# Toeplitz loads of a two-layer depthwise convolution: one queue against two, and 128 equal partitions for x and out

### What does this kernel compute?

```python
x = x + conv31(_gn(x), weight, padding=15) + bias      # depthwise, (32, 192, 56, 56) fp32
k = _make_kernels(weight_coord, radius, weights)       # 11 x 11 taps per channel from 4 hat functions
x = x + conv11(_gn(x), k, padding=5)                   # depthwise
def _gn(v, G=32, eps=1e-05):                           # groups of 6 channels, over 6*56*56 values
    g = v.reshape(B_, G, C_ // G, H_, W_)
    return ((g - mean(g)) / sqrt(var(g) + eps)).reshape(v.shape)
```

### Which lines change?

Every Toeplitz load takes both parities in one transfer, so a block is four transfers. SyncE issues bands 0 and 1, ScalarE bands 2 and 3, after its other work of an iteration. The tap rows are laid over partitions so that each of 4 transfers stores whole runs of 18 x 46 cells (13 KB) instead of runs of 16 or 30 cells; ScalarE issues them. In the opening ScalarE also issues its bands of blocks 0 and 1 ahead of the first normalisation. x and out are laid out by the host as 128 equal partitions (zeros in the missing rows), so each half is one transfer and the memsets of the last band are gone. The first clearing of acc moves from ScalarE to VectorE, that of block 0 wholly to GpSimd, that of toep2 behind job 1.

```diff
             def load_x(h):
-                for part in range(len(X_PARTS)):
-                    sp.dma_start(raw_part(h, part), dram_part(x, h, part)).then_inc(x_landed[h], 16)
+                sp.dma_start(raw_half(h), dram_half(x, h)).then_inc(x_landed[h], 16)
...
+        def load_toeplitz(queue, m, f, padded, target, landed, bands):
+            for q in bands:
+                (lo, hi), rows = f.windows[q], band_rows(q)
+                first = HB - rows
+                width = (hi - lo) * f.cell
+                src = bass.AP(padded, m * f.padded + (lo - HB * q + f.pad + first) * f.cell,
+                              [[f.cell, rows], [f.period, 2 * f.L], [1, width]])
+                slabs = target[2 * (HB * q + first):2 * HB * (q + 1), :].rearrange("p (k n) -> p k n", n=f.slab)
+                queue.dma_start(slabs[:, :, lo * f.cell:hi * f.cell].bitcast(F32), src).then_inc(landed, 16)
...
+            for k in range(T_RING):
+                sp.wait_ge(padded1_begun, 16 * 5)
+                sp.wait_ge(toep1_zeroed[k], 1 + k)
+                load_first(sp, k, SP_BANDS)
...
                     if is_first(n - 1):
                         if k + T_RING < C:
-                            load_first(k + T_RING)
+                            load_first(sp, k + T_RING, SP_BANDS)
...
-            nc.gpsimd.memset(toep1[:, 0, f1.D * f1.slab:].bitcast(F32), 0.0).then_inc(toep1_sums0_zeroed, 1)
+            nc.gpsimd.memset(toep1[:, 0, :].bitcast(F32), 0.0).then_inc(toep1_zeroed[0], 1)
...
         @block.scalar
...
+            def store_taps1(c0, c1, stored):
+                for half in range(2):
+                    for e in range(2):
+                        at = f1.margin * f1.cell + e * f1.plane + half * HALF_L * f1.period
+                        start = QUARTER * (2 * half + e)
+                        act.dma_start(padded1[c0:c1, at:at + HALF_L * f1.period],
+                                      rows1[start + c0:start + c1].rearrange("p l n -> p (l n)")).then_inc(stored, 16)
...
+            store_taps1(0, T_RING, padded1_begun)
             act.wait_ge(bufs_zeroed, 1)
-            nc.scalar.activation(acc[rows].rearrange("p k n -> p (k n)"), xt[rows, AT_EVEN * B:AT_EVEN * B + 1].to_broadcast([B, 8 * BANK]),
-                                 ACT.Copy).then_inc(acc_zeroed, 1)
...
+            clear_block1(0)
+            act.wait_ge(padded1_begun, 16 * 5)
+            act.wait_ge(toep1_zeroed[0], 1)
+            load_first(act, 0, ACT_BANDS)
+            store_taps1(T_RING, C, padded1_stored)
+            clear_block1(1)
+            act.wait_ge(toep1_zeroed[1], 2)
+            load_first(act, 1, ACT_BANDS)
             root(0)
...
+            def reload(n):
+                if n > 0:
+                    act.wait_ge(conv_done, n)
+                    k = ordinal(n - 1)
+                    if is_first(n - 1):
+                        if n == 1:
+                            act.wait_ge(padded1_stored, 16 * 4)
+                        if k + T_RING < C:
+                            load_first(act, k + T_RING, ACT_BANDS)
...
+                    elif next_in_block(k) is not None:
+                        load_second(act, next_in_block(k), ACT_BANDS)
...
             for n in range(len(JOBS)):
                 copy_middle(n)
...
+                reload(n)
...
         @block.vector
...
+            nc.vector.memset(acc[B * (BANDS - 1):P].rearrange("p k n -> p (k n)"), 0.0).then_inc(acc_zeroed, 1)
+            statistics1(0, 0)
```

More of the change, by code:

```diff
@@ L126, in banks_before @@
     return max((k for k in range(n) if banks(k)[0] == banks(n)[0]), default=None)
+SP_BANDS, ACT_BANDS = (0, 1), (2, 3)
 LATE_BLOCKS = 2
@@ L200, in __init__ @@
         self.period = (K + self.margin) * self.cell
-        self.padded = self.L * self.period + self.margin * self.cell
+        self.plane = self.L * self.period
+        self.padded = 2 * self.plane + self.margin * self.cell
         self.windows = []
@@ L211, in taps, with slot @@
         return column, (column - rest) // 2 - self.d0, len(range(column, self.K, 2))
+    def slot(self, k):
+        if not self.nested:
+            return k
+        s0 = self.D
+        t0 = s0 + self.D // 2
+        t1 = t0 + self.D // 4
+        at, parts = 0, ((0, s0), (s0, t0), (t0, t1), (t1, self.L))
+        for k0, k1 in parts:
+            each = (k1 - k0) // 2
+            if k0 <= k < k1:
+                return (k - k0) // each * (self.L // 2) + at + (k - k0) % each
+            at += each
     def products(self, banks):
@@ L279, in conv_norm_kernel @@
         acc = ctx.enter_context(nc.psum_tensor("acc", [P, 8, BANK], F32))
-        padded1 = nc.dram_tensor("padded1", [C, 2, f1.padded], F32)
-        padded2 = nc.dram_tensor("padded2", [C, 2, f2.padded], F32)
+        padded1 = nc.dram_tensor("padded1", [C, f1.padded], F32)
+        padded2 = nc.dram_tensor("padded2", [C, f2.padded], F32)
         x_landed = [sem(f"x_landed{h}") for h in range(X_HALVES)]
@@ L298, in conv_norm_kernel @@
         area2_zeroed = sem("area2_zeroed")
-        toep1_sums0_zeroed = sem("toep1_sums0_zeroed")
-        toep1_taps0_zeroed = sem("toep1_taps0_zeroed")
-        toep1_block1_zeroed = sem("toep1_block1_zeroed")
+        toep1_zeroed = [sem(f"toep1_zeroed{k}") for k in range(T_RING)]
         toep2_zeroed = sem("toep2_zeroed")
         idle_cleared = sem("idle_cleared")
-        last_band_zeroed = sem("last_band_zeroed")
         taps_chain = sem("taps_chain")
@@ L314, in conv_norm_kernel @@
         lead_stored = sem("lead_stored")
+        padded1_begun = sem("padded1_begun")
         padded1_stored = sem("padded1_stored")
@@ L344, in conv_norm_kernel @@
         spare = raw[:, 2:X_RING, :].rearrange("p g n -> p (g n)")
-        row_period = (2 * HB - 1) * f1.cell
-        AT_SUMS1 = f1.L * row_period
-        assert AT_SUMS1 + ROWS * 2 * f1.sums <= 2 * CH * RUN
+        HALF_L, HALF_D, HALF_S = f1.L // 2, f1.D // 2, f1.sums // 2
+        AT_SUMS1 = HALF_L * f1.period
+        assert AT_SUMS1 + K1 * 2 * HALF_S <= 2 * CH * RUN
         AT_WORK1 = 2 * CH * RUN
-        AT_PADDED2 = AT_WORK1 + ROWS * 2 * f1.D
-        AT_WORK2 = AT_PADDED2 + f2.padded
+        AT_PADDED2 = AT_WORK1 + K1 * 2 * HALF_D
+        size2 = f2.plane + f2.margin * f2.cell
+        AT_WORK2 = AT_PADDED2 + size2
         AT_SUMS2 = AT_WORK2 + K2 * 2 * f2.D
@@ L354, in conv_norm_kernel @@
         assert AT_TEMPS + 8 * K2 + 2 * K2 * K2 <= (X_RING - 2) * CH * RUN
-        rows1 = spare[:, 0:AT_SUMS1].rearrange("p (l n) -> p l n", l=f1.L)
-        work1 = spare[:, AT_WORK1:AT_PADDED2].rearrange("p (r d) -> p r d", d=f1.D)
-        sums1 = spare[:, AT_SUMS1:AT_SUMS1 + ROWS * 2 * f1.sums].rearrange("p (r d) -> p r d", d=f1.sums)
+        rows1 = spare[:, 0:AT_SUMS1].rearrange("p (l n) -> p l n", l=HALF_L)
+        work1 = spare[:, AT_WORK1:AT_PADDED2].rearrange("p (r d) -> p r d", d=HALF_D)
+        sums1 = spare[:, AT_SUMS1:AT_SUMS1 + K1 * 2 * HALF_S].rearrange("p (r d) -> p r d", d=HALF_S)
         def rows1_part(part):
-            return rows1[:, :, 0:ROWS * f1.cell].rearrange("p l (r e) -> p e r l", e=2)[:, part]
+            return rows1[:, :, 0:K1 * f1.cell].rearrange("p l (r e) -> p e r l", e=2)[:, part]
         both = slice(0, 2 * QUARTER)
         padded2_tile = spare[both, AT_PADDED2:AT_WORK2]
-        rows2 = padded2_tile[:, 0:f2.L * f2.period].rearrange("p (l r o e) -> p e r o l", l=f2.L, o=2, e=2)
+        rows2 = padded2_tile[:, 0:f2.plane].rearrange("p (l r o e) -> p e r o l", l=f2.L, o=2, e=2)
         work2 = spare[both, AT_WORK2:AT_SUMS2].rearrange("p (k o d) -> p k o d", o=2, d=f2.D)
@@ L464, in band_rows, with raw_half, dram_half, load_first @@
             return HB if q < BANDS - 1 else HB_LAST
[L466 to L471, removed]
+        def raw_half(h, c0=0, c1=CH):
+            return raw[:, h % X_RING, c0 * RUN:c1 * RUN].rearrange("p (c n) -> p c n", n=RUN)
+        def dram_half(tensor, h, c0=0, c1=CH):
+            return tensor[:, h * CH + c0:h * CH + c1, :]
+        def load_toeplitz(queue, m, f, padded, target, landed, bands):
[7 more added lines that the diff above has]
+                queue.dma_start(slabs[:, :, lo * f.cell:hi * f.cell].bitcast(F32), src).then_inc(landed, 16)
+        def load_first(queue, k, bands):
+            load_toeplitz(queue, k, f1, padded1, toep1[:, k % T_RING, :], toep1_landed[k % T_RING], bands)
+        def load_second(queue, k, bands):
+            b = second_block(k)
+            target = toep2[:, b, :] if b < T_RING else toep1[:, 0, (b - T_RING) * f2.block:(b - T_RING + 1) * f2.block]
+            load_toeplitz(queue, k, f2, padded2, target, toep2_landed[b], bands)
         block = ctx.enter_context(nc.Block())
@@ L502, in store @@
-            def store(h, c0=0, c1=CH):
[L503 to L516, removed]
+                sp.dma_start(raw_half(h), dram_half(x, h)).then_inc(x_landed[h], 16)
@@ L518, in _ @@
+            def store(h, c0=0, c1=CH):
```

(158 more changed lines are left out.)

9 lines of the change are left out of this document (2 added, 7 removed).

### What did one profiled run look like?

The page is one execution under the profiler, slowest core; times in us unless marked ns, Lnnn a source line. Parts: engine busy times, 40 slices in busy tenths (PEclk is TensorE's granted clock), DMA queues, the critical chain, the costliest instruction groups (busy, mean ns, idle before and its releaser), DMA issues.

```text
span 566.2 us, 9671 instructions; the slowest of 8 cores (556.7 to 566.2 us)
## 1 busy us (share of the span) xinstructions
PE 437.7 (77%) x3240; PEld 416.6 (74%) x3240; DVE 420.2 (74%) x526; ACT 274.4 (48%) x406; POOL 366.3 (65%) x229
## 2 busy tenths in 40 slices
PE   0062478987955998996997999879969996985883
PEld 0062477987955997996986998868959996974762
DVE  3787066686776388869878989888888857787884
ACT  6543053245545565265266465265456536745430
POOL 7687056526844566927947897487497794546663
PEclk9997588797978898999997999988998997997998
DMA  7599999899799699999997799995992990145532
GB/s 181 93 130 138 202 206 184 154 162 188 137 190 177 121 189 203 177 163 220 206 155 115 146 230 182 180 195 135 158 187 56 228 183 13 26 73 130 138 99 86
DMA packets 134517, 86.85 MB, mean 153 GB/s; under 512 B 75732, under 2 KB 132564, under 8 KB 133028
## 3 DMA queue, kind: packets, MB, share of 16 engines
q1 hardware_dynamic: 134084, 86.22, 83.6%
q10 hardware_dynamic: 384, 0.02, 0.0%
HBM read 75.10 MB, written 11.11 MB: 152 GB/s over the span
## 4 chain that ended last, share of the span: by engine, by line
PE 23%; SPq 17%; DVE 17%; issue 14%; POOL 11%; DMA 9%; ACT 6%; POOLq 1%; DVEq 0%; ACTq 0%
PE acc L1080 23%; SPq L491 15%; DMA toep<-padded 7%; DVE x_lo L921 4%; POOL xt L653 3%; POOL xt L646 3%; DVE xt L902 3%; POOL raw L660 2%; DVE acc L936 2%; DVE x_lo L916 2%; ACT x_hi L718 2%; SPq L516 2%; DMA raw<-x 2%; POOL xt L650 2%; DVE part L892 1%
## 5 line engine op out<-in xcount | busy, mean ns | idle before, releaser
L1080 PE MATMUL acc<-x_hi,toep 128*112 128x224 f32 (+3 forms) x2160 | 428.8, 300 | 120.4 <-DVE x_lo L916 46.6
L1080 PEld LDWEIGHTS acc<-x_hi,toep 128*112 128x112 f32 x2160 | 350.7, 195 | 137.5 <-issue 129.9
L1080 PE MATMUL acc<-x_lo,toep 128*112 128x224 f32 (+3 forms) x1080 | 323.9, 300 | 0.0
L1080 PEld LDWEIGHTS acc<-x_lo,toep 128*112 128x112 f32 x1080 | 211.0, 195 | 3.7
L660 POOL TENSOR_TENSOR raw<-yt,raw 128x896 f32<-128x896 f32 x48 | 133.2, 2777 | 37.3 <-DVE yt L947 37.3
L646 POOL TENSOR_TENSOR xt<-xt 128x960 f32<-128x960 f32 x22 | 49.7, 2258 | 108.0 <-DVE xt L902 107.3
L921 DVE TENSOR_TENSOR x_lo<-xt,x_hi 128x1536 fp32r<-128x1536 f32 (+1 forms) x48 | 105.5, 2199 | 16.3 <-ACT x_hi L718 16.2
L718 ACT ACTIVATE x_hi<-xt 128x1536 fp32r<-128x1536 f32 (+1 forms) x48 | 59.7, 1244 | 75.0 <-POOL xt L651 60.2
L653 POOL TENSOR_TENSOR xt<-xt 128x960 f32<-128x960 f32 x24 | 54.2, 2257 | 39.4 <-DVE xt L902 39.4
L936 DVE TENSOR_TENSOR acc<-acc,yt 128x896 f32<-128x896 f32 x48 | 52.0, 1084 | 30.4 <-PE acc L1080 28.6
L692 ACT ACTIVATE images<-raw,norm 128x896 f32<-128x896 f32 x48 | 55.3, 1153 | 33.7 <-DVE xt L902 21.1
(11 more groups left out here) (71 smaller groups left out, 210.4 us busy)
## 6 DMA issues: line engine op xcount, KB each, us to landing
toep<-padded SPq DMA_DIRECT2D x46, 414.0 KB
toep<-padded SPq DMA_DIRECT2D x46, 351.0 KB
toep<-padded SPq DMA_DIRECT2D x46, 279.0 KB
raw<-x SPq DMA_DIRECT2D x8, 1008.0 KB, 8.7
out<-raw SPq DMA_DIRECT2D x7, 1008.0 KB, 6.0
toep<-padded SPq DMA_DIRECT2D x96, 58.5 KB
toep<-padded SPq DMA_DIRECT2D x46, 103.5 KB
toep<-padded SPq DMA_DIRECT2D x48, 47.2 KB
```

The costliest lines, as they stand in the source:

```text
L1080: last = nc.tensor.matmul(dst, matrix(n, w, part), src[:, cols].rearrange("p (j b) -> p j b", b=B), start=(m == matrices[0][0] and part == ...
```

### How long did it take before?

| what | before |
|---|---|
| time, median of 3 | 564.35 us |
| profiled execution: its time / span of its slowest core | 567.75 us / 566.2 us |
| PE busy (matmul) | 437.7 us, 77% |
| DVE / POOL / ACT busy | 420.2 / 366.3 / 274.4 us |
| DMA queue q1: packets, MB, share of 16 engines | 134084, 86.22 MB, 83.6% |
| chain that ended last: PE, SP's issues, DVE, issue | 23%, 17%, 17%, 14% |
| PE idle until toep<-padded had landed | 46.3 us, 8 times |

### What happened to the run time?

Run time went up by 20.6%.

The changed kernel takes 679.67 us (median of 4 runs, 679.05 to 684.15) where the kernel before takes 564.12 us beside it: a ratio of 1.206, 95% interval 1.201 to 1.212. It is 115 us slower; 574 us were forecast, in a range up to 600.

The account below looks back on a forecast made before the run. Up to 220 us TensorE was held bound by Toeplitz blocks not landed (45.4 us of waiting), then by its matmuls and operand preparation on ScalarE, VectorE and GpSimd. 564.35 - 7 + 9 + 8 = 574 us, range 545 to 600.

Parts of the forecast that it names:

- Opening: At the start: job 0 starts some 10 us later, job 1 follows without its 18.5 us wait; 7 us gained.
- Jobs 2 to 8: ScalarE asks late, so a job takes 18 to 19 us against 17.2; about 1.5 us lost six times, 9 us.
- ScalarE's issuing: By packets, issuing bands 2 and 3 costs ScalarE about 4.8 us per 31x31 block, some 6 us per pair.
- After job 8: In each of 16 later pairs, ScalarE's 6 us of issuing about fills its idle gaps; 0.5 us lost, 8 us.
- The way to the other side: Two queues land blocks early, ScalarE's issues fit its gaps, most of 45.4 us waiting goes: 540 us; chance of faster 0.36.

### Why was the prediction wrong?

The prediction said 574 us, slower by 10, and the kernel takes 679.67 us, slower by 115. The direction was right, but for a cause that the prediction did not have, and the size was not. The main cause is the place of ScalarE's request for its half of job n+1's Toeplitz block: it stands at the end of ScalarE's iteration, behind the making of x_hi for job n+2, which in the nearly alone 31x31 jobs has to wait until job n is done. Job, request, transfer and the next job thus run one after the other. The number that shows it: with ScalarE's request moved to the start of its iteration (in all iterations but one) and nothing else changed, the kernel takes 577.4 us, 102.3 of the 115.6 us less. Moving it only for jobs up to 8 takes 580.9 us, so that nearly all of this lies in them. And the kernel before, given only the wait for x_hi ahead of its requests for bands 2 and 3, goes from 564.1 to 627.6 us. That the rest of the 102.3 us comes from the statistics and normalisations ahead of the request, and from longer transfers, is read from the traces and was not tried part by part.

- **Opening: seven us gained, right.** It was forecast that job 0 would start some 10 us later, as ScalarE issues its transfers ahead of the first normalisation, and that job 1 would follow without its wait of 18.5 us. Job 0's first matmul moved from 33.48 to 43.66 us, and ScalarE's copy of the middle bank for channel 1 (once in each 31x31 job) came at 62.4 instead of 71.7 us, 9.3 us gained.
- **Jobs 2 to 8: nine us lost, the step that failed.** The prediction let ScalarE ask once the middle of the running job was done plus "some 7 us of its own work", with 4.8 us of issuing and about 2 us to land, 18 to 19 us a job. It took that work as free of waits. In it stands the making of x_hi for job n+2, into the place that job n still reads. Channels 1 to 8 took 216.5 us, 30.9 us a job, against 116.6 us before: 99.9 us lost. In a job begun at 89.37 us, ScalarE copied the middle bank after 6.1 us (4.7 forecast), asked 11.4 us later, 5.6 of them idle until TensorE was done (7 forecast), and the next job began 12.3 us after that (6.8 forecast): 29.9 us in all. So the transfer was mis-sized too, and with the job over nothing hid it; the trace before had 8.64 us from the last request to the landing of job 1's block. In two of the seven steps ScalarE also waited for VectorE's numbers of a new group ahead of its request, and they took 34.7 and 34.2 us. In the one step without the wait for x_hi, channel 7 to 8, the time was 20.4 us, near the forecast. The trace before could have told it: among its waits, in the row below, ScalarE's x_hi waits for TensorE 22.8 us in 9 times, up to 6.6 us each, and the code has the wait on conv_done in high_inner.

```profile
ACT x_hi L708 <- PE acc L1080: 22.8, 9, 6.6
```

- **ScalarE's issuing: 4.8 us for its half of a 31x31 block and some 6 us with a pair of blocks (31x31 and 11x11), sized wrong.** The estimate shared out SyncE's 11.12 us for a block, and for a pair a row of 46.40 us that also holds pauses (its 48 issues take 42.4 us), by packets. In the changed kernel ScalarE's two transfers of a half mostly took 1.35 us; only four such pairs of transfers took 4.7 to 6.0 us.
- **After job 8: eight us lost, slower as forecast, but too small and only in part by the way forecast.** Measured 21.1 us (399.0 against 377.9). The forecast had ScalarE's issues overrun its idle gaps, and its middle copies did stand behind issues for 19.6 us. But TensorE also waited 50.0 us for blocks there against 3.3 us before, which the forecast did not have. Asking first in these jobs took most of this waiting away (44.5 to 6.2 us) and gave back only some 3.6 us of the kernel's time. With SyncE asking for everything the stretch takes 376.9 us, and 390.4 us with ScalarE asking first; the two kernels differ by 19.4 us in all (557.95 and 577.4). Sending half of the requests through ScalarE and its queue therefore costs that much even in the best place tried. In the traces its middle copies stand behind its own issues for 31.7 us when it issues and for nothing when SyncE does, and TensorE waits 43.3 against 32.6 us for blocks. How the 19.4 us divide between these two, and whether the second queue itself has a share, stays open.
- **The way to the other side, 540 us with most of the 45.4 us of waiting gone, did not come.** With SyncE asking for everything in joined transfers, the best kernel tried, the time was 558 us and 32.6 us of waiting for blocks remained.

The Trainium skill, in the section "Issuing engines are not separate DMA queues" of the page "DMA: Bandwidth & Descriptors", says that transfers asked for by different engines run on the same 16 DMA engines and that several issuers save only the time to initiate them. The runs agree that a second issuing engine brings no speed of transfer, and they show a cost beside it: two queues in the loop, even with the early request, took 577.4 us, and one took 558.0.

### What carries over to other kernels?

A DMA request moved to a compute engine inherits every wait that stands ahead of it in that engine's program. Before moving it, list these waits and ask whether one of them is for the very job that was to hide the transfer; if so, put the request at the head of the iteration, or leave it to an engine with nothing else to do. Where a kernel's blocks are double buffered, a request one job late is no small delay but the end of the overlap: look in the slices for TensorE and DMA busy in turn.

### What did the runs show of the hardware that was not expected?

The granted clock fell with the waits. In the windows below (length, busy us and matmuls of TensorE and its weight loads, the other engines, granted clock, DMA share, GB/s) the mean clock of the changed kernel is 0.72 of full speed, where the kernel before had 0.80 in a window around one job. TensorE was granted 0.50 (1.2 GHz) from 107.5 us on, while it stood idle, and still for the first 4.3 us of the job that began at 119.25 us.

```profile
104.00:134.00 30.00, 13.87 (x108) 13.72 (x108) 11.44 (x15) 6.53 (x14) 8.54 (x5) 0.72 0.46 79
115.00:120.00 5.00, 0.75 (x4) 0.78 (x5) 0.00 (x0) 0.00 (x0) 5.00 (x4) 0.50 0.49 78
125.00:130.00 5.00, 5.00 (x50) 5.00 (x49) 0.62 (x1) 0.88 (x2) 0.00 (x0) 1.00 0.00 0
```

```profile
82.00:97.00 15.00, 14.10 (x108) 13.96 (x108) 9.92 (x13) 6.08 (x15) 11.00 (x6) 0.80 1.09 193
```

The 108 matmuls of a job took 13.87 us here and 14.10 before, as a job before began at 0.50 too, and over the whole kernel TensorE was busy for 439.5 and 437.7 us. Against the kernel before, a mean clock of 0.859 instead of 0.915 on the slowest core was thus a sign of the waiting and not a cause of the time. Against the kernel in which ScalarE asks first (0.929, busy for 431.3 us) TensorE's work took 8 us more, a small part of the 102.3 us.

The issue of the same pair of transfers on ScalarE (bands 2 and 3 of a 31x31 block) took 1.35 us with the DMA engines free (at 263.36 us, DMA share 0.00) and 4.86 us in the kernel in which ScalarE asks first (at 60.77 us, share 1.13). A busy DMA share is not what decides it, for in the changed kernel the same pair also took 1.35 us with a share of 1.21:

```profile
171.73 1.35 ACTq L492 DMA_DIRECT2D toep<-padded  x2
```

In the loops of jobs of both kernels the issues of more than 4.7 us began within 3 us of SyncE's request for a part of x, or right behind another such issue. That this is the reason was not tried. On a compute engine the operations behind a long issue stand with it, as the idle time of 3.60 us before channel 1's middle copy shows.
